# A vision tower on eight cores: the first softplus by the exp table, two B quads fanned out by the PE, softplus spread over units

## The edit

Softplus of the first direction no longer uses Sigmoid: ScalarE computes e = exp(-|x|), and VectorE forms 2 + e, its reciprocal, and the product. VectorE's four softplus steps are no longer in one place, except for the first chunk: for the others one step is put behind each of several scans. The PE spreads the first two B quads over 128 partitions in PSUM, by matmuls with a column of the identity repeated, and the first two `times_B` read them there. The read-back of the rows starts with B quad 2 and C quad 0. The second weight load of expert pair 1 stood behind the rows before, the first one ahead of them; now both stand behind. PSUM banks and the places of some side jobs move along.

```diff
-AT_DT_FIRST, AT_TANH, AT_X, AT_PROJ_PE, AT_PROJ, AT_STEP_PE, AT_STEP, AT_RATIO = 1, 1, 1, 2, 4, 4, (6, 6, 7), 8
-AT_SQUARE, AT_DT = (8, 11), (8, 11)
+AT_TANH, AT_X, AT_PROJ_PE, AT_PROJ, AT_STEP_PE, AT_STEP, AT_RATIO = 2, 2, 3, 4, 4, (5, 5, 6), 7
+PE_ROWS = 2
+AT_SQUARE = (7, 9)
+AT_SOFTPLUS = ((1, 1, 2, 2), (7, 8, 9, 10), (11, 12, 13, 14))
...
-                order = ((0, 0), (1, 0), (2, 0), (3, 0), (0, 1), (1, 1), (2, 1), (3, 1)) if s == 0 else \
+                order = ((2, 0), (0, 1), (3, 0), (1, 1), (0, 0), (1, 0), (2, 1), (3, 1)) if s == 0 else \
...
             pair_load(0)
-            w1_load(1)
             s_tok.wait_filled(sp, NT - 1)
             state_rows(0)
-            w2_load(1)
+            pair_load(1)
...
-            step_out(0, 0)
-            ratio(0, slice(0, 1))
+            def first_exp(some):
+                own.wait()
+                act.activation(e_t[:, some], e_t[:, some], ACT.Exp, scale=-1.0).then_inc(step_exp_ready, 1)
+            first_step_out(0)
+            first_exp(slice(0, 1))
+            for c in range(1, DC):
+                first_step_out(c)
             step_squares(0, slice(0, 1), 0)
-            for c in range(1, DC):
-                step_out(0, c)
-            ratio(0, slice(1, 3))
-            du_out(0)
-            load_table(ACT.Exp)
+            first_exp(slice(1, 3))
...
+            def first_ratio(some, n, part):
+                if part == 0:
+                    dve.wait_ge(step_exp_ready, n + 1)
+                    own.step(TS(g_t[:, some], e_t[:, some], 2.0, None, ALU.add))
+                elif part == 1:
+                    own.wait()
+                    own.step(dve.reciprocal(g_t[:, some], g_t[:, some]))
+                else:
+                    own.wait()
+                    TT(e_t[:, some], e_t[:, some], g_t[:, some], ALU.mult).then_inc(ratio_ready, 1)
...
             def times_B(at):
+                if at < PE_ROWS:
+                    s_b0.wait_filled(dve, 2 * at + 1)
+                    dve.wait_ge(du_ready, 1)
+                    TT(hbuf[:, at, :].rearrange("p (b n t) -> p b n t", b=2, n=2), b_quad(at),
+                       du[0][:, 0, :].unsqueeze(1).unsqueeze(1).broadcast_to([128, 2, 2, T]), ALU.mult)\
+                        .then_inc(times_b, 1)
+                    return
...
             times_B(0)
+            first_ratio(slice(1, 3), 1, 0)
             for at in range(ALL_UNITS):
-                if at + 1 < ALL_UNITS:
+                if 1 < at < ALL_UNITS - 1:
                     times_B(at + 1)
                 scan(at)
-                if at == AT_DT_FIRST:
-                    softplus(0, slice(1, 3), 1)
+                if at == 0:
+                    for part in (1, 2):
+                        first_ratio(slice(1, 3), 1, part)
+                for n, (s, some) in enumerate(((0, slice(1, 3)), (1, slice(0, 1)), (1, slice(1, 3)))):
+                    for part in range(4):
+                        if at == AT_SOFTPLUS[n][part]:
+                            softplus_part(s, some, 1 + n, part)
+                if at < 2:
+                    times_B(at + 1)
+                    for c in ((0, 1), (2,))[at]:
+                        x_half(1, c)
...
+            stepped(0)
+            for p in range(PE_ROWS):
+                for b in range(2):
+                    i = 2 * p + b
+                    s_b0.fill(pe, i)
+                    for j in range(2):
+                        n = 32 + QUAD * p + 2 * b + j
+                        ins = mm(bank(s_b0.at[i], 128, j * T, (j + 1) * T), ident[32:64, n:n + 1].broadcast_to([32, 128]),
+                                 proj[0][32:64], True, True)
+                    ins.then_inc(s_b0.filled, 1)
             inner(s_xc, DC + 1, 1, 128)
-            stepped(0)
             inner(s_xc, DC + 2, 1, 256)
+            pe.wait_ge(times_b, 1)
```

More of the change, by code:

```diff
@@ L65 @@
 TOKEN_LOADS = 2
-AT_DT_FIRST, AT_TANH, AT_X, AT_PROJ_PE, AT_PROJ, AT_STEP_PE, AT_STEP, AT_RATIO = 1, 1, 1, 2, 4, 4, (6, 6, 7), 8
-AT_SQUARE, AT_DT = (8, 11), (8, 11)
-AT_Z_PE, AT_Z, AT_ZS = ((0, 3, 7), (8, 10, 11)), ((3, 5, 8), (11, 12, 13)), ((5, 8, 10), (13, 15, 15))
+AT_TANH, AT_X, AT_PROJ_PE, AT_PROJ, AT_STEP_PE, AT_STEP, AT_RATIO = 2, 2, 3, 4, 4, (5, 5, 6), 7
+PE_ROWS = 2
+AT_SQUARE = (7, 9)
+AT_SOFTPLUS = ((1, 1, 2, 2), (7, 8, 9, 10), (11, 12, 13, 14))
+AT_Z_PE, AT_Z, AT_ZS = ((1, 3, 7), (8, 10, 11)), ((3, 4, 8), (11, 12, 13)), ((5, 8, 10), (13, 15, 15))
 AT_OUT_PE, AT_OUT_NEXT = 12, (17, 19)
@@ L361, in build_tower @@
         s_xp, s_st, s_z, s_out = stage("xproj", "act"), stage("step", "act"), stage("z", "act"), stage("out", "dve")
-        s_xhT = s_turn
+        s_xhT, s_b0 = s_turn, stage("b_quads", "dve")
         for k in (0, 1):
@@ L370, in build_tower @@
             use(s_cv, k, "dve")
-        for k in (2, 3, 6):
+        use(s_xc, 2, "dve")
+        use(s_xp, 7, "act")
+        for k in (3, 0, 1):
+            use(s_st, k, "act")
+        for k in (6, 7, 4, 5):
+            use(s_b0, k, "dve")
+        for k in (3, 2):
             use(s_xc, k, "dve")
[L373 to L376, removed]
+        for k in (6, 7):
+            last_user.pop(k)
+        for k in (6, 7, 6):
             use(s_cv, k, "dve")
@@ L500, in build_tower @@
         ratio_ready, squares_ready = sem("ratio_ready"), sem("squares_ready")
+        step_exp_ready = sem("step_exp_ready")
         dt_ready, du_ready, du_copied = sem("dt_ready"), sem("du_ready"), sem("du_copied")
@@ L536, in y_of, with b_quad @@
             return bank(Y_BANK if k < 2 * DC - 1 else LAST_Y_BANK, 128, 0, T)
+        def b_quad(p):
+            return psum[3 - p][:, :].rearrange("p (b x) -> p b x", b=2)[:, :, 0:2 * T].rearrange(
+                "p b (n t) -> p b n t", n=2)
         def decay_of(at):
@@ L915, in du_out @@
                 act.wait_ge(du_ready, (1, 2, 2, 3, 4, 4)[k])
-                if k >= 1:
-                    act.wait_ge(times_b, QUADS * k)
+                act.wait_ge(times_b, max(QUADS * k, PE_ROWS))
                 act.activation(bank(DU_BANK, 128, 0, T), du[k // DC][:, k % DC, :], ACT.Copy).then_inc(du_copied, 1)
@@ L929, in _, with first_step_out @@
             copy_out(s_xp, 0, proj[0], place(s_xp, 0, 64))
-            step_out(0, 0)
-            ratio(0, slice(0, 1))
-            step_squares(0, slice(0, 1), 0)
-            for c in range(1, DC):
-                step_out(0, c)
-            ratio(0, slice(1, 3))
-            du_out(0)
-            load_table(ACT.Exp)
+            def first_step_out(c):
+                s_st.wait_filled(act, c)
+                b_c = dt_b[0][:, c:c + 1]
+                own.step(act.activation(e_t[:, c, :], place(s_st, c), ACT.Abs, bias=b_c))
+                act.activation(relu_t[:, c, :], place(s_st, c), ACT.Relu, bias=b_c).then_inc(s_st.taken["act"], 1)
+            def first_exp(some):
[5 more added lines that the diff above has]
+                first_step_out(c)
+            step_squares(0, slice(0, 1), 0)
+            first_exp(slice(1, 3))
             def decay_unit(at):
@@ L948, in decay_unit @@
                 if at == 1:
-                    s_cv.wait_taken(act, 2 * DC - 1)
+                    s_xc.wait_taken(act, 2 * DC - 1)
                 if at % UNITS < 2:
@@ L962, in _ @@
                     du_out(at // QUADS + 1)
+                if at == 1:
+                    step_squares(0, slice(1, 3), 1)
+                    du_out(0)
                 if at == AT_TANH:
-                    step_squares(0, slice(1, 3), 1)
                     for c in range(DC):
@@ L1197, in z_silu, with softplus_part @@
                 STT(zs[s][:, c, :], tanh_t[:, c, :], 1.0, zs[s][:, c, :], ALU.add, ALU.mult).then_inc(z_ready, 1)
[L1199 to L1206, removed]
+            def softplus_part(s, some, n, part):
+                if part == 0:
+                    dve.wait_ge(squares_ready, 2 * n + 1)
+                    own.step(STT(dt[s][:, some], dt[s][:, some], ATANH[0][0], e_t[:, some], ALU.add, ALU.mult))
+                elif part == 1:
+                    dve.wait_ge(squares_ready, 2 * n + 2)
+                    own.wait()
+                    own.step(STT(dt[s][:, some], g_t[:, some], ATANH[1][0], dt[s][:, some], ALU.add, ALU.mult))
+                elif part == 2:
+                    own.wait()
+                    TT(dt[s][:, some], dt[s][:, some], relu_t[:, some], ALU.add).then_inc(dt_ready, 1)
+                else:
+                    dve.wait_ge(dt_ready, n + 1)
+                    TT(du[s][:, some], dt[s][:, some], xconv[s][:, some], ALU.mult).then_inc(du_ready, 1)
             for c in range(DC):
@@ L1213, in _, with xc_copy @@
             dve.wait_ge(xc_edges_zeroed, 1)
-            for c in range(DC):
+            def xc_copy(c):
                 s_xc.wait_filled(dve, DC + c)
@@ L1217, in _ @@
                     .then_inc(s_xc.taken["dve"], 1)
-            softplus(0, slice(0, 1), 0)
-            for c in range(DC):
-                x_half(1, c)
```

(28 more changed lines are left out.)

## The program it belongs to

```python
proj = jnp.einsum('bld,ed->ble', xconv, W_x)
dtr, Bt, Ct = proj[..., :12], proj[..., 12:28], proj[..., 28:]
dt = jax.nn.softplus(jnp.einsum('blr,dr->bld', dtr, W_dt) + b_dt)
A = -jnp.exp(A_log)
# for each token, with 384 channels d and 16 states n:
dA = jnp.exp(d[..., None] * A)
h = dA * h + (d * u)[..., None] * b[:, None, :]
y = jnp.einsum('bdn,bn->bd', h, c)
```

## Baseline

| What | Value |
|---|---|
| Time, median of 2 executions | 419.62 us (418.31 to 420.93) |
| Profiled execution, its own time | 418.15 us |
| Span of its slowest core | 416.4 us |
| Busy: PE, VectorE, ScalarE, GpSimd | 76%, 42%, 29%, 20% of the span |
| Chain that ended last: PE, VectorE, DMA | 42%, 23%, 23% of the span |
| VectorE busy in 60 to 65, 75 to 80, 90 to 110 us | 5.00 of 5, 4.97 of 5, 20 of 20 us |
| GpSimd product with C, 128x784, mean of one | 1898 ns |
| VectorE scan, 128x784, mean of one | 1778 ns |
| VectorE product with B, 128x784, mean of one | 958 ns |
| DMA share in 120 to 130, 130 to 140, 140 to 150 us | 0.91, 0.00, 0.83 |
| DMA share in 150 to 190 us | 0.98 to 0.99 |

### One profiled run, no edit

The page is one execution under the profiler, slowest core; times in us unless marked ns, Lnnn a source line. Parts: engine busy times, 40 slices in busy tenths (PEclk is TensorE's granted clock), DMA queues, the critical chain, the costliest instruction groups (busy, mean ns, idle before and its releaser), DMA issues.

```text
span 416.4 us, 6837 instructions; the slowest of 8 cores (408.2 to 416.4 us)
## 1 busy us (share of the span) xinstructions
PE 316.6 (76%) x2738; PEld 253.0 (61%) x2738; DVE 175.8 (42%) x367; ACT 119.1 (29%) x315; POOL 83.8 (20%) x136
## 2 busy tenths in 40 slices
PE   7991676867688778788866546565796898899997
PEld 6880566867587445454544323433592796689996
DVE  0745999999965110101110000000369546706101
ACT  2568289745402111101010000000142002335230
POOL 1900465557500000000000000001464102000000
PEclk9997589879999899999998899679696999999999
DMA  8957999989894399999999999999999600000000
GB/s 199 296 206 194 315 315 319 223 289 350 297 327 153 144 332 315 338 345 342 344 334 352 342 342 321 326 351 290 213 218 213 140 2 2 0 2 2 0 2 14
DMA packets 18731, 94.79 MB, mean 228 GB/s; under 512 B 4068, under 2 KB 5579, under 8 KB 10636
## 3 DMA queue, kind: packets, MB, share of 16 engines
q1 hardware_dynamic: 18700, 94.35, 72.9%
HBM read 94.15 MB, written 0.20 MB: 227 GB/s over the span
## 4 chain that ended last, share of the span: by engine, by line
PE 42%; DVE 23%; DMA 23%; issue 7%; ACT 4%; SPq 1%; POOL 0%; DVEq 0%; ACTq 0%; POOLq 0%
PE ps L1512 39%; DMA arena<-in_e_w 18%; DVE arena L1239 5%; DVE arena L1231 4%; DMA arena<-bc_rows 2%; DMA arena<-in_patches 2%; DVE arena L1203 1%; ACT arena L855 1%; PE ps L1744 1%; DMA bc_rows<-arena 1%; PE ps L1520 1%; ACT arena L1003 1%; ACT ps L954 1%; DVE arena L1204 1%; DVE arena L562 1%
## 5 line engine op out<-in xcount | busy, mean ns | idle before, releaser
L1512 PE MATMUL ps<-arena 128*32 128x192 f32 (+14 forms) x1936 | 190.9, 397 | 56.4 <-DMA arena<-in_e_w 22.9
L1512 PEld LDWEIGHTS ps<-arena 128*32 128x32 f32 (+11 forms) x1936 | 139.0, 138 | 94.3 <-issue 72.7
L1512 PE MATMUL ps<-arena,ident 128*128 128x196 f32 (+1 forms) x204 | 49.1, 400 | 22.5 <-POOL arena L758 16.4
L855 ACT ACTIVATE arena<-ps 128x384 f32<-128x384 f32 (+9 forms) x40 | 16.8, 429 | 152.5 <-PE ps L1512 127.3
L1512 PE MATMUL ps<-ident 128*128 128x128 f32 x438 | 59.1, 290 | 1.6 <-POOL ident L715 1.6
L1338 DVE COPY arena<-ps 128x384 f32<-128x384 f32 x16 | 8.9, 557 | 120.8 <-PE ps L1512 120.8
L1512 PEld LDWEIGHTS ps<-arena,ident 128*128 128x128 f32 (+1 forms) x204 | 42.0, 226 | 28.7 <-POOL arena L758 18.6
L1512 PEld LDWEIGHTS ps<-ident 128*128 128x128 f32 x438 | 55.6, 203 | 5.5 <-issue 3.6
L758 POOL TENSOR_TENSOR arena<-arena 128x784 f32<-128x784 f32 x22 | 41.7, 1898 | 49.1 <-DVE arena L1239 27.1
L1239 DVE TENSOR_TENSOR_SCAN arena<-ps,arena 128x784 f32<-128x784 f32 x24 | 42.6, 1778 | 0.0
L954 ACT ACTIVATE ps<-arena 128x192 f32<-128x192 f32 x96 | 34.9, 411 | 21.4 <-DVE arena L1239 21.4
(11 more groups left out here) (200 smaller groups left out, 199.1 us busy)
## 6 DMA issues: line engine op xcount, KB each, us to landing
arena<-in_e_w SPq DMA_DIRECT2D x63, 1152.0 KB, 24.4
arena<-bc_rows SPq DMA_DIRECT2D x16, 392.0 KB, 7.5
arena<-in_mlp_w SPq DMA_DIRECT2D x10, 576.0 KB, 17.1
arena<-in_e_w SPq DMA_DIRECT2D x2, 576.0 KB, 37.3
arena<-in_patches SPq DMA_DIRECT2D x2, 294.0 KB, 5.4
arena<-in_tok_w SPq DMA_DIRECT2D x2, 288.0 KB, 3.8
arena<-in_fwd_w_in SPq DMA_DIRECT2D x1, 576.0 KB
arena<-in_bwd_w_in SPq DMA_DIRECT2D x1, 576.0 KB
```

Of the source, the lines that this page charges most:

```text
L855: act.activation(dst, src, func, **kw).then_inc(s.taken["act"], 1)
L1512: return pe.matmul(dst, lhsT, rhs, start=start, stop=stop)
```

## Measured

Slower: a run takes 1.9% more time than it did.

The changed kernel took 427.39 us (median of 11 runs, 425.50 to 431.51), the kernel before 419.05 us (10 runs); the ratio is 1.0191, with an interval of 1.0163 to 1.0219. In the longest of the 11 runs one die had a lower granted clock, and such slow runs are left out of every ratio here.

What follows compares the result with a forecast made beforehand. VectorE was taken to bound the stretch from the first scan to near 113 us. Terms: -6.5 + 3.2 - 3 + 1.5 = -4.8, and some 1 us for blocked steps, about -6 us: 413.5 us, range 409.5 to 417.5.

Steps and rivals of the forecast that it cites:

- The two blocked steps in the second direction (3 us) go: VectorE, second direction's softplus: two steps held up by GpSimd products would no longer be, saving 3 us.
- About 1.5 us of new wait: Around unit 7: sigmoid, squares and decays lose their cover, adding about 1.5 us of wait.
- 6.5 us early: Kernel start: without the DRAM trip the first scan starts at about 32 us, not 38.73, a gain of 6.5 us.
- The three vector steps: First softplus: three short added VectorE steps of about 0.36 us each, against a saved table load of 1.28 us.
- What is given back: Reciprocal and product for chunks 1 and 2 (about 1.2 us), other direction's second product and three halvings (about 2): 3.2 us.
- Some 1 us for blocked steps avoided in the first direction: VectorE, first direction's softplus: fewer steps held up by GpSimd, some 1 us saved, though blocking stays.
- It should pass through: The gain of about 6 us should reach the kernel's time, as DMA is idle from 130 to 140 us, ring full.
- The way to slower that the prediction named: Blocked steps in every early unit (4.5 us) plus late ScalarE around units 7 to 10 (3 us): 421 us.

## Looking back

### Why the prediction was wrong: the single steps moved the blocking, and ScalarE lost its cover

The forecast was 6 us faster (413.5 us, range 409.5 to 417.5); measured were 427.39 against 419.05 us, ratio 1.0191 (1.0163 to 1.0219). It was wrong in direction.

**The main cause is the second direction's schedule.** With the softplus steps back in one place and ScalarE's step outputs, ratio and squares back in their units, and everything else of the change kept, the kernel took 421.24 us beside 420.84, ratio 1.0015 (0.9979 to 1.0051): 0.0176 of the ratio, about 7.4 us, is gone. That schedule does harm in two ways. With only the steps in one place the ratio was 1.0139 (1.0065 to 1.0214); with only ScalarE's places put back it was 1.0121 (1.0074 to 1.0168). The scans tell the two apart better: from scan 3 to scan 23 the changed kernel needs 67.2 us in the median core, 64.2 with the steps in one place, 64.4 with ScalarE's places put back, 60.6 with both, and the kernel before needs 60.4.

**"The two blocked steps in the second direction (3 us) go": they went, and others were blocked in their place.** The mechanism was read rightly. A VectorE step with two SBUF inputs that starts after GpSimd's product has started takes about as long as the product; with the product left out, such a step fell from 2.03 to 0.57 us, and the z step (`z_silu`, six short instructions that the change did not edit) from 2.00 to 0.35. The Trainium skill, page "SBUF — State Buffer", section "SBUF: two separate sides", says that VectorE and GpSimd contend for one port pair as an exclusive lock, for the whole instruction, and counts VectorE instructions with two SBUF inputs in, against a GpSimd instruction that reads SBUF. The trace agrees: the scans and the products with B, which read one input from PSUM, keep 1.77 to 1.79 and 0.94 to 0.98 us throughout. What failed was the inventory. Only the first step behind a scan is sure to get ahead of GpSimd. In units 10 and 13 this place had belonged to a z step; a softplus step took it, and the z step behind it paid. In unit 8 the z step had come after the whole softplus, when the product was over; now it came second and paid too. The second z step of unit 15, a near thing before, was held up as well. The z steps went from 2.0 to 8.6 us in all, and the first softplus step of unit 7, which had to wait for ScalarE, started behind GpSimd and took 1.82 us. The second direction's softplus steps and the z steps together took 13.6 us where they had taken 8.7: 4.8 us lost, where a gain of 3 was forecast. Priced alone, with ScalarE's places as before, the single steps cost about 4.4 us (1.0121 against 1.0015), by the scans 3.8.

**"About 1.5 us of new wait" at ScalarE was right in kind and too small.** ScalarE needs two table loads of 1.28 us, a 0.79 us Sigmoid and three squares between two decays around unit 7 or 8. Before, VectorE's four softplus steps behind scan 8, one of them held up for 1.89 us, filled this time, and VectorE had no idle gap. In the changed kernel VectorE waited 3.5 us in all between scan 3 and scan 22 on the slowest core: 1.76 us ahead of scan 6, where the step outputs, one unit earlier, wait for the PE, which waits for GpSimd; 0.40, 0.32 and 0.62 us on the way to scan 8; and 0.40 us in unit 14. The 1.76 us came only on the three cores whose PE had a granted clock of 0.50 there; on the other five, at 0.96 to 1.00, the wait was at most 0.19 us and the sum about 1.9. With the steps in one place and ScalarE still early, the wait ahead of scan 8 alone was 2.78 us. Priced alone, ScalarE's earlier places cost about 5.2 us (1.0139 against 1.0015), by the scans 3.5. The forecast looked at units 7 to 10 only and left out the units 5 and 6.

**"6.5 us early" at the first scan was 2.7 us on the slowest core, and 3.6 after the copy of `proj` in the median.** The 6.5 us were read on one core, and that core had the latest first scan of the eight before the change: 14.6 us after its copy of `proj`, with a median of 12.05. Besides, two terms were mis-sized. The three vector steps were costed at 0.36 us each; the reciprocal took 1.38 us on 196 columns and 2.58 on 392. The Trainium skill, page "VectorE: DVE Perf Modes", section "Walkthrough: the 8-slice pipeline in each mode", says that Reciprocal is an iterative divide with a repeat count of 8; the trace agrees in kind, with 2.58 us where the 392-wide multiply takes 0.57. The other term was left out: the PE spreads the B quads ahead of the next part of the other direction's input, and VectorE's copy of that part, which stands ahead of the softplus, came after an idle 2.42 us for the PE.

**"What is given back" was forecast at 3.2 us and was 4.8 up to scan 3.** The head start of 3.6 us was a loss of 1.2 us there. The 2.58 us reciprocal, costed at some 0.6 us, more than accounts for the difference. Yet it is not the main cause: with the first ratio by Sigmoid again and all else changed, the kernel took 426.96 us, and the median core had scan 3 0.9 us earlier and scan 23 only 0.2 us. On three cores that waited only 0.36 us ahead of scan 6, 1.5 us of it lasted to the end; on the four with the PE's clock at 0.50 there, VectorE waited some 1.8 us.

**"Some 1 us for blocked steps avoided in the first direction" did not come.** Two softplus steps of the first direction took 2.03 and 2.09 us, as before (2.08 and 2.09).

**The early start bought nothing.** Even with the reciprocals and the second direction's schedule both undone, the fan-out of B by the PE brought nothing measurable: 418.83 beside 418.55 us, ratio 0.9993 (0.9962 to 1.0023). The wait for the rows had not been empty; a product with B and three halvings ran in it, about 2 us, and these went between the scans.

**"It should pass through" held, in the other direction.** The last scan began 8.0 us later in the median core, and the kernel ended 8.3 us later. The DMA had its ring full and stood still for 10 us before the expert stage, in both kernels.

**The way to slower that the prediction named was right in kind, and at 421 us too small.** It put blocked steps together with a late ScalarE. But it looked for the blocked steps in the early units, where they did not grow, and its 421 us still count on the gains of 6.5 and 3 us.

What stays open: why the harm of the two halves of the schedule does not quite add up. Alone they cost 3.8 and 3.5 us by the scans, together 6.6; by the times 4.4 and 5.2 alone and 7.4 together, with an interval of 6 us on the run that has only the steps in one place. The changed kernel was not measured again beside these runs, so the 7.4 us compare ratios that were taken at different times. Nor is it shown what made the PE's clock differ between the cores.

### What to carry to other kernels

When an instruction of a busy engine is moved, list what stood in the slot that it takes and who follows it: a slot that is cheap because it precedes the other engine's start holds one short instruction for certain, and a second one by luck. A block of work that looks like a delay may be the cover of another engine's table loads; before spreading it out, ask what that engine does in the same time. Read a forecast from more than the slowest core: the longest wait of eight is not the wait of all. A wait at the head of a chain is only worth what does not already run in it, and an operation without a row in the trace, a reciprocal above all, should be priced by a measurement and not by a neighbour's duration.

### What the runs showed of the hardware that was not expected

- VectorE's RECIPROCAL costs 1.38 us for 128x196 and 2.58 us for 128x392 in float32, 6.1 ns per further column ((2577 - 1379) / 196), where a multiply of the same shape takes 0.36 and 0.57 us, about 1.1 ns per further column. The reciprocal takes the same with the product with C left out (1378 and 2578 ns).
- Which of the two engines is held up can hang on less than the trace resolves. The pair of z steps behind scan 15 took 2.28 us in the changed kernel, where GpSimd's product began 0.23 us after the pair (at 102.79 us) and took 1.84 us. With the second direction's schedule put back, the product again began 0.23 us after the pair, but the pair took 0.61 us and the product 2.10. VectorE's and GpSimd's timelines of that run:

```profile
93.79 0.61 DVE L1219 SCALAR_TENSOR_TENSOR arena<-arena 128x196 f32<-128x196 f32 x2
```

```profile
94.02 2.10 POOL L770 TENSOR_TENSOR arena<-arena 128x784 f32<-128x784 f32 x1 [0.70 <-DVE arena L1293]
```

- The clock of one engine can set the wait of another. In the changed kernel the three cores whose PE was at a granted clock of 0.50 (the 1.2 GHz level) ahead of the second direction's step outputs had VectorE wait 1.76 to 1.79 us for ScalarE ahead of scan 6; on the five at 0.96 to 1.00 the wait was at most 0.19 us.
- A second limit lies close behind the first: with GpSimd's product left out and VectorE free of blocking, VectorE waited 4.86 us at unit 12 on the slowest core for the rows of the second direction, which share the queue with the expert weights. With the first ratio by Sigmoid and the second direction's schedule put back, two cores already waited 1.4 to 1.5 us for them. Blocked time taken away there would first meet this wait.
